# Four stages joined into one stage of slots: norms, recurrent part, gate and routing of a pair issued between the experts of earlier pairs

**Trace summary.** How to read it: one execution, slowest core, us unless ns; L and a number is a source line. 1 busy time by engine, 2 the same in 40 slices (tenths; PEclk the granted TensorE clock), 3 DMA queues, 4 the chain that set the end, 5 groups by cost and what they waited for, 6 DMA issues and landing times. The chain is left out here.

```text
span 3166.9 us, 62620 instructions
## 1 busy us (share of the span) xinstructions
PE 2971.2 (94%) x19816; PEld 2281.9 (72%) x19816; DVE 2200.7 (69%) x7381; ACT 2016.4 (64%) x6255; POOL 1716.5 (54%) x2842
## 2 busy tenths in 40 slices
PE   6899999999999999999999999999988578799999
PEld 4677777777777777777777777777764224699998
DVE  4677777788887788888877887888765565433333
ACT  3666666777777777777777777777755332344444
POOL 5777777766666676666666666666662230000000
PEclk9999999999999999999999999999999799899999
DMA  2000000000000000000000000000000000000000
GB/s 56 8 8 8 8 8 8 2 1 21 2 1 1 1 1 1 21 2 2 1 1 1 1 1 1 2 1 1 1 3 2 0 0 27 4 11 10 10 10 10
DMA packets 23116, 20.78 MB, mean 7 GB/s; under 512 B 3768, under 2 KB 19760, under 8 KB 22832
## 3 DMA queue, kind: packets, MB, share of 16 engines
q1 hardware_dynamic: 20784, 13.10, 1.4%
q0 software_dynamic: 2048, 4.20, 0.9%
HBM read 13.09 MB, written 4.19 MB: 5 GB/s over the span
## 5 line engine op out<-in xcount | busy, mean ns | idle before, releaser
L439 POOL TENSOR_SCALAR lay_probs<-lay_probs,lay_inverse 128x256 f32<-128x256 f32 (+1 forms) x2048 | 887.0, 452 | 658.7 <-DVE lay_inverse L704 642.8
L890 ACT ACTIVATE lay_probs<-lay_probs,lay_least 128x256 f32<-128x256 f32 (+1 forms) x2048 | 903.3, 442 | 445.3 <-DVE lay_least L695 445.3
L695 DVE CUSTOM_DVE_ANT_0 lay_probs<-lay_ps_unit,lay_mask 128x256 f32<-128x256 f32 (+1 forms) x2048 | 589.6, 353 | 62.9 <-PE lay_ps_unit L502 62.4
L709 DVE COPY lay_probsT<-lay_ps_unit 128x512 f32<-128x512 f32 x512 | 351.2, 686 | 180.1 <-PE lay_ps_unit L527 178.6
L502 PEld LDWEIGHTS lay_ps_unit<-lay_K,lay_Q 64*128 64x128 f32 x4096 | 333.6, 187 | 124.9 <-issue 92.1
L502 PE MATMUL lay_ps_unit<-lay_K,lay_Q 64*128 64x256 f32 (+1 forms) x4096 | 406.8, 338 | 8.2 <-DVE lay_probsT L709 8.2
L890 ACT ACTIVATION_READ_ACCUMULATOR lay_probs<-lay_probs,lay_least 128x1 f32 x2048 | 382.6, 187 | 0.0
L429 POOL TENSOR_TENSOR lay_hidden_lo<-lay_hidden,lay_hidden_hi 128x512 fp32r<-128x512 f32 x256 | 323.6, 1283 | 17.7 <-ACT lay_hidden_hi L883 17.7
L1898 DVE SCALAR_TENSOR_TENSOR exp_total<-exp_ps_y,exp_route_now,exp_total 128x128 f32<-128x128 f32 x512 | 144.2, 344 | 271.9 <-PE exp_ps_y L1814 271.9
L1861 ACT ACTIVATE exp_hidden<-exp_ps_hidden,exp_b_col 128x512 f32<-128x512 f32 x256 | 175.9, 687 | 244.0 <-PE exp_ps_hidden L1804 244.0
L405 POOL TENSOR_TENSOR lay_O_lo<-lay_O,lay_O_hi 128x512 fp32r<-128x512 f32 x256 | 329.2, 1286 | 0.7 <-ACT lay_O_hi L912 0.7
(11 more groups left out here) (289 smaller groups left out, 6538.0 us busy)
## 6 DMA issues: line engine op xcount, KB each, us to landing
out<-exp_total SPq DMA_DIRECT2D x16, 256.0 KB, 2.3
first_raw<-in_L_tok_W SPq DMA_DIRECT2D x8, 256.0 KB, 5.1
first_raw_q<-in_L_tok_Wq SPq DMA_DIRECT2D x4, 256.0 KB, 2.6
first_raw_k<-in_L_tok_Wk SPq DMA_DIRECT2D x4, 256.0 KB, 2.9
first_raw_v<-in_L_tok_Wv SPq DMA_DIRECT2D x4, 256.0 KB, 3.8
first_raw_o<-in_L_tok_Wo SPq DMA_DIRECT2D x4, 256.0 KB, 4.6
all_expert_w<-in_L_ffn_w SPq DMA_DIRECT2D x1, 1024.0 KB, 5.3
all_expert_w<-in_L_ffn_w SPq DMA_DIRECT2D x8, 128.0 KB, 4.7
```

What stands on the lines that cost most here:

```text
L439: gp.tensor_scalar(probs[k % 2][:, a:b], probs[k % 2][:, a:b], inverse[k % 2][:, q:q + 1], 1.0, ALU.mult, ALU.mult)\
L695: dve.tensor_tensor_reduce(out=probs[k % 2][:, a:b], in0=unit_ps[k % 2][h][:, own:own + width], in1=mask[:, 2 * P - width:2 * P], scale=SC ...
L709: dve.tensor_copy(probsT[k % 2][:, 0:4 * P], unit_ps[k % 2][0][:, :]).then_inc(turned_out[0], 1)
L890: act.activation(own, own, ACT.Exp, bias=least[k % 2][:, q:q + 1], scale=-1.0, accum_out=sums[k % 2][:, q:q + 1]).then_inc(exped, 1)
```

**Timings so far.**

| | before |
|---|---|
| time, median of 3 runs | 3168.95 us (3167.53 to 3169.7) |
| profiled execution, its time | 3168.74 us |
| profiled execution, span | 3166.9 us |
| granted clock of TensorE, mean | 0.98 |
| PE busy | 2971.2 us (94%) |
| DVE busy | 2200.7 us (69%) |
| ACT busy | 2016.4 us (64%) |
| POOL busy | 1716.5 us (54%) |

**Computes.**

```python
h = tok_layers(emb[x] + pos)                  # 4 attention layers, unchanged by the diff but for some extra work at their end
r = layernorm(h)                              # first norm
h = h + recurrent(r)                          # recurrent() holds a second norm of r (with ln_w, ln_b):
    # z = layernorm(r) * ln_w + ln_b;  xg, v = split(z @ W_in.T)
    # v = conv1d(v, 5 taps);  states = complex linear scan over time of v @ Bn.T
    # out = gelu(xg) * real(states @ C.T);  return out @ W_out.T + b_out + r
f = layernorm(h)                              # third norm
logits = f @ gate_w + gate_b                  # 8 experts, the best 2, softmax over the two
h = h + sum_e weight_e * (relu(f @ w1_e + b1_e) @ w2_e + b2_e)      # all 8 experts are computed
```

**Change tried.** The norm, recurrent, routing and experts stages become one, `fused_stage`. It runs in 145 slots. In slot `s` pair `p` does its step `k = s - 8p`, for `k` from 0 to 16 (norms 0 to 2, recurrent part 3 to 8, third norm 11 to 13, gate and routing 14 to 16); from slot 16 on, each slot also does one expert unit (`u = s - 16`). So the experts of a pair begin 16 slots after its first norm, and the steps of the two pairs behind it stand between them in each engine's program. The variance is now a product of 512 columns with a constant matrix of 1/128, which leaves it on all partitions and columns; Sqrt on ACT and the reciprocal on DVE then work on 128x512 tiles, three of each for a pair, and the spread products with their diagonals are gone. Normalized activations are kept for one pair only. Routing is done pair by pair on 32 columns. The tables of cosines, sines and decay of the recurrent part are computed in 40 small steps on DVE within the last ten pairs of the layers. The slots are unrolled in the program.

```diff
 # layers_stage
+        TABLES = TOTAL - 10
+                    if g >= TABLES:                                   # VectorE
+                        tables.tables_on_vector(dve, (g - TABLES) * JS + j - 1)
+                    if g == TABLES and j == 0:                        # ScalarE
+                        tables.exponents_on_scalar(act)
+                    if g == TABLES and j == 3:
+                        tables.sines_on_scalar(act)
-class Skewed:
-def norm_stage(nc, prefix, hT, X, ident, eps, recurrent=None, gate=None, beside=None):
-def recurrent_stage(nc, hT, X, ident, weights):
-def routing_stage(nc, logits, routes, tiles, E):
-def experts_stage(nc, hT, X, routes, ident, weights, out):
+def fused_stage(nc, hT, ident, weights, experts, eps, out):
+    LEAD = 2 * E
+    UNITS = PAIRS * E
+    SLOTS = LEAD + UNITS + 1
...
+        def steps(s):
+            return [(p, s - p * E) for p in range(PAIRS) if 0 <= s - p * E <= LEAD]
...
+        def _(pe):
+            def second(u, tiles):
+                e = u % E
+                if tiles[0] == 0:
+                    pe.wait_ge(hidden_out, u * 2 + 2)
+                    if u >= 2:
+                        pe.wait_ge(y_added, (u - 1) * T)
...
+                if k == 1:
+                    if p >= 1:
+                        pe.wait_ge(product_made, p)
+                    pe.wait_ge(squares1, p + 1)
+                    pe.matmul(even_ps[:, :], mean[:, :], squared1[:, :], start=True, stop=True).then_inc(variances1, 1)
+                if k == 3:
+                    if p >= 1:
+                        pe.wait_ge(h_made, p)
+                    pe.wait_ge(X_made, p + 1)
+                    pe.matmul(odd_ps[:, :], w_inT[:, :], X[:, :], start=True, stop=True).then_inc(projected, 1)
...
+            for s in range(1, SLOTS):
+                u = s - LEAD
+                if has_unit(u):
+                    first(u, 0)
+                if has_unit(u - 1):
+                    second(u - 1, [0, 1])
+                if has_unit(u):
+                    first(u, 1)
+                if has_unit(u - 1):
+                    if (u - 1) % E == 0:
+                        start((u - 1) // E)
+                    second(u - 1, [2, 3])
+                for p, k in steps(s):
+                    step(p, k)
...
+        def _(act):
+                if k == 1:
+                    act.wait_ge(variances1, p + 1)
+                    if p >= 1:
+                        act.wait_ge(x1_made, p)
+                    for n in (1, 0):
+                        act.activation(root1[n][:, :], even_ps[:, :], ACT.Sqrt, bias=eps_of[n][:, :],
+                                       scale=1.0 + n * eps).then_inc(roots1, 1)
...
+        def _(dve):
+            def ahead(p, k):
+                if k == 2:
+                    for m, n in enumerate((1, 0)):
+                        dve.wait_ge(roots1, 2 * p + m + 1)
+                        dve.reciprocal(inverse1[n][:, :], root1[n][:, :]).then_inc(inverses1, 1)
+                    dve.wait_ge(inverses1, 2 * p + 1)
+                    if p >= 1:
+                        dve.wait_ge(X_made, p)
+                    dve.tensor_tensor(x2[:, :], centre_ps[:, :], inverse1[1][:, :], ALU.mult).then_inc(x2_made, 1)
...
+                if k == 13:
+                    dve.wait_ge(roots2, p + 1)
+                    dve.reciprocal(inverse2[:, :], root2[:, :]).then_inc(inverses2, 1)
+                    dve.wait_ge(inverses2, p + 1)
+                    if p >= 1:
+                        dve.wait_ge(gate_run, p)
+                        dve.wait_ge(x_hi_made, p)
+                    dve.tensor_tensor(X2[:, :], centre_ps[:, :], inverse2[:, :], ALU.mult).then_inc(X2_made, 1)
...
+            for s in range(SLOTS):
+                for p, k in steps(s):
+                    ahead(p, k)
+                if has_unit(s - LEAD - 1):
+                    add_expert(s - LEAD - 1)
+                for p, k in steps(s):
+                    behind(p, k)
```

More of the change, by code:

```diff
@@ L68, in columns, with embed_stage @@
     return tensor[:, bass.ds(start, count)]
-def embed_stage(nc, hT, ident, ids, emb, pos, index, pos_rows, pairs, beside=None):
+def embed_stage(nc, hT, ident, ids, emb, pos, index, pos_rows, pairs, beside, tables):
     vocab = emb.shape[0]
@@ L106, in _ @@
             sp.dma_start(pos_rows[:, :, :], pos[0:SEQ, :].rearrange("(t p) d -> p t d", p=P)).then_inc(pos_in, DMA)
-            if beside:
-                beside(sp)
+            beside(sp)
+            tables.load(sp)
         @block.gpsimd
         def _(pool_e):
+            tables.zero_on_gpsimd(pool_e)
             pool_e.memset(ident[:, :], 0.0).then_inc(ident_made, 1)
@@ L1244, in __init__ @@
         self.nu, self.theta, self.gamma = (pool.sbuf(name, [P, 1]) for name in ("nu", "theta", "gamma"))
-        self.loaded = pool.sem("loaded")
-        self.loads = 17
+        self.norm_w = pool.sbuf("norm_w", [P, 1])
+        self.norm_b = pool.sbuf("norm_b", [P, 1])
+        self.gate = pool.sbuf("gate", [P, E])
+        self.gate_row = pool.sbuf("gate_row", [P, E])
+        self.tiny = [pool.sbuf(f"tiny{t}", [P, 1]) for t in range(8)]
+        self.turns_i = pool.sbuf("turns_i", [P, 1], I32)
+        self.cos = pool.sbuf("cos", [P, 2, SEQ])
+        self.sin = pool.sbuf("sin", [P, 2, SEQ])
+        self.part = [pool.sbuf(f"part{t}", [P, SEQ]) for t in range(2)]
+        self.decay = pool.sbuf("decay", [P, 2, SEQ])
+        self.loaded = pool.sem("loaded")
+        self.gate_row_zeroed = pool.sem("gate_row_zeroed")
+        self.exped = pool.sem("exped")
+        self.angles = pool.sem("angles")
+        self.sined = pool.sem("sined")
+        self.chain = pool.sem("chain")
+        self.loads = 21
+        self.chained = 0
     def load(self, sp):
@@ L1689, in experts_stage @@
     T = PAIR // P
+    W = T * E
+    BEFORE = (TAPS - 1) // 2
+    PADDED = SEQ + TAPS - 1
     PAIRS = hT.shape[1] // PAIR
-    assert FS == 2 and T * E <= P
+    LEAD = 2 * E
+    UNITS = PAIRS * E
+    SLOTS = LEAD + UNITS + 1
+    assert FS == 2 and W <= P
     out_v = out.rearrange("(i t p) d -> i p t d", t=T, p=P)
     with ExitStack() as ctx:
-        pool = Pools(nc, ctx, "exp")
-        w1_raw, b1_rows, w2_sb = weights.w1, weights.b1_rows, weights.w2
+        pool = Pools(nc, ctx, "fus")
+        w_in, w_out, B, conv, conv_bias = weights.w_in, weights.w_out, weights.B, weights.conv, weights.conv_bias
+        C_rows, out_bias, loaded = weights.C_rows, weights.out_bias, weights.loaded
+        cos_flat = weights.cos[:, :, :].rearrange("p s t -> p (s t)")
+        sin_flat = weights.sin[:, :, :].rearrange("p s t -> p (s t)")
+        decay_flat = weights.decay[:, :, :].rearrange("p s t -> p (s t)")
+        w1_raw, b1_rows, w2_sb = experts.w1, experts.b1_rows, experts.w2
+        centre = pool.sbuf("centre", [P, P])
+        mean = pool.sbuf("mean", [P, P])
+        ones = pool.sbuf("ones", [P, P])
+        eps_of = [pool.sbuf(f"eps{n}", [P, 1]) for n in range(2)]
+        gate_bias = pool.sbuf("gate_bias", [P, W])
+        w_inT = pool.sbuf("w_inT", [P, P])
+        w_outT = pool.sbuf("w_outT", [P, P])
+        BT = pool.sbuf("BT", [N, P])
+        taps = [pool.sbuf(f"taps{t}", [P, P]) for t in range(3)]
+        C_cos = pool.sbuf("C_cos", [P, N])
+        C_sin = pool.sbuf("C_sin", [P, N])
+        bias_B = pool.sbuf("bias_B", [P, 1])
+        bias_im = pool.sbuf("bias_im", [P, 1])
+        bias_re = pool.sbuf("bias_re", [P, 1])
+        squared1 = pool.sbuf("squared1", [P, PAIR])
+        squared2 = pool.sbuf("squared2", [P, PAIR])
+        root1 = [pool.sbuf(f"root1{n}", [P, PAIR]) for n in range(2)]
+        root2 = pool.sbuf("root2", [P, PAIR])
+        inverse1 = [pool.sbuf(f"inverse1{n}", [P, PAIR]) for n in range(2)]
+        inverse2 = pool.sbuf("inverse2", [P, PAIR])
+        x1 = pool.sbuf("x1", [P, PAIR])
+        x2 = pool.sbuf("x2", [P, PAIR])
+        X = pool.sbuf("X", [P, PAIR])
+        X2 = pool.sbuf("X2", [P, PAIR])
+        v_pad = pool.sbuf("v_pad", [P, 2, PADDED])
+        gated = pool.sbuf("gated", [N, PAIR])
+        Bv = pool.sbuf("Bv", [P, PAIR])
+        Bv_turned = pool.sbuf("Bv_turned", [P, PAIR])
+        drive_c = pool.sbuf("drive_c", [P, PAIR])
+        drive_s = pool.sbuf("drive_s", [P, PAIR])
+        drive = pool.sbuf("drive", [P, PAIR])
+        state = pool.sbuf("state", [P, PAIR])
+        state_c = pool.sbuf("state_c", [P, PAIR])
+        state_s = pool.sbuf("state_s", [P, PAIR])
+        product = pool.sbuf("product", [P, PAIR])
+        rank_i = pool.sbuf("rank_i", [P, W], I32)
+        rank, logits, reaches, taken, rest, second_best = (
+            pool.sbuf(name, [P, W]) for name in ("rank", "logits", "reaches", "taken", "rest", "second_best"))
+        top = [pool.sbuf(f"top{n}", [P, T]) for n in range(2)]
+        best, gap, ratio, whole = (pool.sbuf(name, [P, T]) for name in ("best", "gap", "ratio", "whole"))
+        share = [pool.sbuf(f"share{n}", [P, T]) for n in range(2)]
```

(215 more changed lines are left out.)

901 lines of the change are left out of this document (287 added, 614 removed).

**Forecast.** PE's work was taken to bound each pair, plus a short wait for DVE's reciprocals. Layers' end 2361 us, lead 85, 14 pairs 581, last two pairs 34 and 28, tables 5 and end 3 gave 3097 us, range 3050 to 3145.

**After the run.** New time over old: 0.9831, so faster.

| | before | after |
|---|---|---|
| time, median | 3169.32 us (3167.53 to 3172.02, 4 runs) | 3115.61 us (3115.33 to 3117.8, 4 runs) |
| ratio | | 0.9831, 95% interval 0.9814 to 0.9848 |
| span of the profiled execution | 3166.9 us | 3116.0 us |
| last write of the layers ends at | 2368.6 us | 2399.6 us |
| from there to the end | 798.3 us | 716.4 us |

The kernel is 53.7 us faster. The profiled spans differ by 50.9 us, and they say from where: the stretch behind the layers is 81.9 us shorter, and the layers end 31.0 us later.

The account below looks back on a forecast made before the run.

Parts of the forecast that it names:

- PE at about 39 us a pair: Joined stage: experts' 27.6 us, eleven fp32 products of 512 columns 10.1 us and gate 1.5 us make PE's work per pair.
- 41.5 us with a wait of some 2 us: Joined stage: the input projection waits some 2 us for two reciprocals in one slot of in-order DVE; 14 pairs cost 581 us.
- The price of a wide reciprocal: Norms on DVE: 6.25 ns a column, so about 3.35 us for 512 columns, three times a pair, 10 us.
- DVE's load a pair: Joined stage: accumulations 11.0 us, 512-column operations and scan 9.5, small routing operations 4, reciprocals 10; in all 34 us, below PE.
- The lead of 85 us: Start of the joined stage: 16 slots without experts, bound by the chains of pairs 0 and 1, an estimated 85 us.
- the rest: From first expert product to the end: 14 pairs 581 us, last two pairs 34 and 28, the end 3.
- the tables in the layers, where DVE has room, 5: Last ten pairs of the layers: the table steps moved there would cost 5 us, as DVE has room.
- the base: End of the layers, where the forecast's sum starts: taken as 2361 us.

**Why the prediction was right in its sign and range, and which step missed.**

The kernel went from 3169.32 to 3115.61 us; the forecast was 3097 us, between 3050 and 3145.

**The main cause: each pair's chains now run beside the experts of earlier pairs.** Shown by leaving the experts out of the changed kernel: the norms, recurrence, gate and routing by themselves, in the same places of the program, took 37.5 us a pair (at a mean granted clock of 0.72; some 29 us, an estimate, if all of the longer products are taken off). The experts by themselves took 27.6 us a pair in the kernel before, with PE busy throughout. One behind the other that would be some 57 to 65 us a pair; together they take 41.0 us, because the experts' products fill PE's waits in the chains. The kernel before needed 27.6 + 22.8 = 50.4 us a pair: its skewed loops ran a pair's chains at 22.8 us, so that without the overlap the new form would have been slower.

Two things make the 41.0 us less than the 50.4. PE waits 2.5 us a pair where it waited about 7. And PE is busy 38.5 us a pair where it was busy about 43. Most of this second part is work that is gone: in the kernel before the products that spread the norms' inverses took 35.7 and 17.3 us and the one-column variances 16.7 and 16.1 us, 5.4 us a pair in all, and the two variances of 512 columns that stand in their place take some 2 us, which leaves some 3.3 us a pair, an estimate from busy times. The rest was not parted; the granted clock, 1.00 where it was 0.88 in the stages between layers and experts, is in it. Whether the dropped products would have saved anything in the old row of stages, where PE waited on chains, was not tried.

From the first expert product to the end the 16 pairs took 636.3 us, 39.8 us each, as the last two are cheaper. In the kernel before it was 798.3 us from the layers' end to the end of the program, 162.0 us more. Of these the lead, in which no experts run yet, takes back 80.1: 81.9 us remain behind the layers, and 31.0 of them are lost again by the later end of the layers.

**PE at about 39 us a pair, and 41.5 us with a wait of some 2 us for the two reciprocals of the first norm: right in size.** Measured are 38.5 us busy and 41.0 us a pair, with 2.18 us of wait behind the two reciprocals in each. The forecast put this wait at the input projection; it stands one product ahead of it, at the centring product of the third norm of the pair before, which needs the bank that the products behind the reciprocals read. That the chain from the variance over these reciprocals sets what a pair takes beyond PE's work, and not DVE's load, was left open by the forecast and is shown by two runs that take the same kind of work from DVE. With one of the first norm's two reciprocals replaced by a copy a pair took 38.6 us and the kernel 3077.58 us (0.9685 of the kernel before). With the third norm's reciprocal replaced by a copy DVE was busy 3.6 us less a pair, but a pair still took 41.0 us in the mean (40.4 us where the granted clock stayed at 1.00) and the kernel 3116.35 us (0.9807 of the kernel before, the same as the change within the intervals).

**The price of a wide reciprocal: right.** The forecast drew a line through 203 ns for 8 columns and 553 ns for 64 and came to 3.35 us for 512; it took 3.32 to 3.35 us. DVE's load a pair was forecast as 34 us (its terms add up to 34.5) and was 32.7 us busy; here two misses offset each other. Two products that meet a product on POOL took 1.62 and 1.77 us in place of 0.7, and successive operations overlap in the trace: their durations add up to some 36 us in 32.7 us of busy time.

**The lead of 85 us and the rest: near.** The lead took 80.1 us, and from the first expert product to the end it was 636.3 us against the 646 forecast. The lead was an estimate without a sum behind it, so its closeness is partly luck.

**The term that missed: "the tables in the layers, where DVE has room, 5".** With the table steps put back at the head of the joined stage, and all else left as it was, the layers ended 24.3 us earlier: that, not 5 us, is what the steps cost the layers. DVE was busy 80% of eight of these pairs in the kernel before (223.36 of 279.30 us), and this was read as room. It was not: PE was busy for 279.26 of the same 279.30 us, and with the steps in, eight pairs held 26.0 us more DVE time and lasted 24.4 us longer. The waits show engines that wait for each other in turn (PE for POOL's probabilities, POOL for DVE's inverse, DVE for PE's products), so that a delay on one of them comes back to PE; that this is why DVE's idle time took in nothing is a reading of these waits. The place in a round was tried and is not the cause: with the steps ahead of a copy that DVE waits for, in place of a round's end, the layers ended at 2400.6 us against 2399.6. In the layers the steps are also longer: eight operations on one column took 678 ns each beside POOL's work and 160 ns at the head, and all steps together 15.5 us of DVE at the head against 26.0 us in the layers. How much of the 24.3 us is due to the longer operations was not tried apart. As the block at the head cost less than the layers lost, the kernel with the tables put back was the faster one, 3107.94 us, 0.9778 of the kernel before against 0.9831.

**A smaller slip: the base.** The sum began at 2361 us as the end of the layers; their last write ended at 2368.6 us. These 7.6 us, and some 7 us by which the layers ended late for other reasons (with the tables out of them the end was 2375.3), add to the miss; the faster lead and pairs take about 15 us of it back. So the 19 us by which the profiled span exceeds the forecast are 19 us of tables and 14 us of base, less 15 us: the number came this near because misses offset each other. Most of the 7 us is there by the thirteenth pair of the first layer (4.5 us with the change, 4.0 us with the tables put back), long before the first table step; what causes it was not tried.

**What to carry to other kernels.**

Chains of small dependent steps can be hidden behind a stage in which one engine is busy throughout and the others are not. Price them by that engine's added work, and then look for the chain for which it still waits: here 2.8 us of DVE time taken out of that chain gave 2.4 us a pair, and 3.6 us taken from the same engine elsewhere at most 0.6. The share of idle time is no measure of room: DVE was idle for 20% of a stretch in which PE had no gap, and 26.0 us of added DVE time made the stretch 24.4 us longer. Small work is also priced by what runs beside it: the tables cost DVE 15.5 us at the head of the joined stage, beside a nearly idle POOL, and 26.0 us in the layers.

**What the runs showed of the hardware that was not expected.**

In the stretches shown here, DVE operations on SBUF that meet a POOL product which began first end only when that product has ended. The timeline of the changed kernel in the layers, POOL and DVE:

```profile
2112.31 2.50 POOL L433 TENSOR_TENSOR lay_hidden_lo<-lay_hidden,lay_hidden_hi 128x512 fp32r<-128x512 f32 x2
...
2112.99 0.61 DVE L1102 TENSOR_SCALAR recw_part<-recw_sin,recw_tiny 128x4 f32<-128x4 f32 x1
2113.64 1.19 DVE L1103 SCALAR_TENSOR_TENSOR recw_cos<-recw_cos,recw_tiny,recw_part 128x4 f32<-128x4 f32 x1
2114.86 0.23 DVE L1105 TENSOR_SCALAR recw_part<-recw_cos,recw_tiny 128x4 f32<-128x4 f32 x1
```

POOL runs two products of 1.25 us from 2112.31 to 2114.81 us. DVE's two operations on four columns end at 2113.60 and 2114.83 us, about where the first and the second of them end, and the one behind them is back at 0.23 us. In the joined stage the same shows on whole tiles: the product with the cosines took 1.62 us beside POOL's product with the sines, and 0.68 us in the kernel before. The other way round, where DVE's product of the state began first, 0.04 us ahead, DVE took 0.69 us and POOL's product 1.77 us in place of 1.28. The Trainium skill, "SBUF — State Buffer", section "SBUF: two separate sides", says that DVE and GpSimd share one pair of ports and that whichever starts first holds it for a whole instruction: a GpSimd operation, or a DVE operation that runs in a two-port mode or reads two inputs from SBUF (these last only against a GpSimd operation that reads SBUF). The trace agrees by those times, and by the accumulations, which read one input from PSUM: they took 340 ns in the joined stage and 344 ns before, and eight of them took 2.15 us from 2743.56 us on, though a POOL product ran beside them from 2743.72 to 2744.99 us.
